# Three batches of the third layer's sums are moved into the last full turn of the middle stage

## The diff under test

In the turn nearly the spread of the first block's factors moves on TensorE from behind the turned matrices to behind the last y product. VectorE normalises batches 0 and 1 and takes the remainder of batch 0 ahead of v_lo(0), takes the remainder of batch 1 and normalises batch 2 behind the diagonals, and takes the remainder of batch 2 behind the metric. ScalarE rounds batches 0 and 1 ahead of the first rounding of v, and batch 2 behind the second. The second round of four squares for the norms moves on ScalarE from the turn nearly into the turn last, behind the scaling of k_l. TensorE makes the squares of three batches in a row at the start of the turn last, before the first crosses; from batch 3 on the order is that of before.

```diff
@@ -1394,10 +1394,12 @@
             A, B, C = ga is not None, g is not None, gp is not None
             last, nearly = C and not B, B and C and not A
             if last:
+                pe.wait_ge(kl_ok, nb)
+                for i in range(AHEAD):
+                    sums.squares(pe, i)
                 for i in range(nb):
-                    if i == 0:
-                        pe.wait_ge(kl_ok, nb)
-                    sums.squares(pe, i)
+                    if i >= AHEAD:
+                        sums.squares(pe, i)
                     for k in (2, 3):
                         if i == TAIL[f"sums_{k}"]:
                             block_sums(k)
@@ -1446,6 +1448,8 @@
                 mprod(1)
             if B:
                 yprod(3)
+            if nearly:
+                spread(0)
             if A:
                 l0(3)
             if B:
@@ -1466,8 +1470,6 @@
             if B:
                 m_g_turned()
                 a_s_turned()
-                if nearly:
-                    spread(0)
                 vprod(3)
                 pe.wait_ge(tg_ok, g + 1)
 
@@ -1569,6 +1571,7 @@
                         sums.high_part(act, i)
                     if i == TAIL["scaled"]:
                         kernel_l_scaled()
+                        square_round(in_loop + 2)
                     if i == TAIL["kt"]:
                         kt_hi()
                     if i in TAIL["norm"]:
@@ -1629,6 +1632,9 @@
                 y_hi(3)
             if rounds:
                 square_round(rounds[0])
+            if nearly:
+                sums.high_part(act, 0)
+                sums.high_part(act, 1)
             if following is not None:
                 xw_hi_(0, following)
             if A:
@@ -1641,6 +1647,8 @@
             if B:
                 less_diagonal()
                 v_hi(1)
+            if nearly:
+                sums.high_part(act, 2)
             if A:
                 ht_hi(0)
                 ht_hi(1)
@@ -1652,11 +1660,6 @@
                 ht_hi(2)
             if B:
                 exp_g()
-            if nearly:
-                sums.high_part(act, 0)
-                square_round(rounds[1])
-                for i in range(1, AHEAD):
-                    sums.high_part(act, i)
             if A:
                 ht_hi(3)
             if B:
@@ -1882,6 +1885,7 @@
                 for i in range(nb):
                     if i >= AHEAD:
                         normalise(i)
+                    if i > AHEAD:
                         sums.low_part(dve, i - 1)
                     if i == TAIL["k_sum"]:
                         kernel_sum()
@@ -1963,11 +1967,21 @@
                 stats_a(3)
             if following is not None:
                 xw_lo_(0, following)
+            if nearly:
+                normalise(0)
+                normalise(1)
+                sums.low_part(dve, 0)
             if B:
                 v_lo(0)
                 diagonals()
+            if nearly:
+                sums.low_part(dve, 1)
+                normalise(2)
+            if B:
                 v_lo(1)
                 metric_l()
+            if nearly:
+                sums.low_part(dve, 2)
             if A:
                 ht_lo(0)
                 ht_lo(1)
@@ -1978,15 +1992,8 @@
             if B:
                 distances()
                 kernel_l()
-            if nearly:
-                normalise(0)
-            if B:
                 kernel_g()
                 coefficients()
-            if nearly:
-                for i in range(1, AHEAD):
-                    normalise(i)
-                    sums.low_part(dve, i - 1)
             if A:
                 ht_lo(3)
             if B:
```

## The computation

```python
x = _layernorm(x + _L0_gnn_ref(x, adj, L0_gnn_bias), axis=-1)
x = _layernorm(x + _L1_gnn_ref(x, adj, L1_gnn_W_lang, ..., L1_gnn_log_sigma), axis=-1)
x = _layernorm(x + _L2_gnn_ref(x, adj, L2_gnn_bias), axis=-1)
x = _layernorm(x + _L3_gnn_ref(x, adj, adj, L3_gnn_bias), axis=-1)
...
def _ada_gcn(xn, weight, bias):            # in _L0_gnn_ref and _L2_gnn_ref
    x_norm = xn / jnp.maximum(jnp.linalg.norm(xn, axis=-1, keepdims=True), 1e-12)
    mean_sim = jnp.einsum('nbl,mbl->nm', x_norm, x_norm) / B
...
def _L1_gnn_ref(h, causal_mask, W_lang, W_grav, W_V, W_O, gate_logit, log_sigma):
    z_l = jnp.einsum('bnd,ed->bne', h, W_lang)
    z_g = jnp.einsum('bnd,ed->bne', h, W_grav)
    v = jnp.einsum('bnd,ed->bne', h, W_V)
...
    K_l = _row_stochastic_causal(A_l, causal_mask)
    K_g = _row_stochastic_causal(A_g, causal_mask)
    K = w_l * K_l + (1.0 - w_l) * K_g
    out = jnp.einsum('bnm,bmd->bnd', K, v)
    return jnp.einsum('bnd,ed->bne', out, W_O)
```

## Baseline

| | before |
|---|---|
| median of three runs | 1502.7 us (1501.88 to 1503.77) |
| the profiled execution's own time | 1497.82 us |
| its span in the trace | 1496.1 us |
| TensorE (PE) busy | 1420.5 us, 95% |
| VectorE (DVE) busy | 1149.1 us, 77% |
| ScalarE (ACT) busy | 840.3 us, 56% |
| GpSimd (POOL) busy | 596.2 us, 40% |
| granted TensorE clock, mean | 0.98 |

### Profiler output for the unedited kernel

The page is one execution under the profiler, slowest core; times in us unless marked ns, Lnnn a source line. Parts: engine busy times, 40 slices in busy tenths (PEclk is TensorE's granted clock), DMA queues, the critical chain, the costliest instruction groups (busy, mean ns, idle before and its releaser), DMA issues. The chain is left out here.

```text
span 1496.1 us, 26700 instructions
## 1 busy us (share of the span) xinstructions
PE 1420.5 (95%) x7544; PEld 1195.5 (80%) x7544; DVE 1149.1 (77%) x2947; ACT 840.3 (56%) x1553; POOL 596.2 (40%) x928
## 2 busy tenths in 40 slices
PE   6998998999999999999999999998998978999996
PEld 5887886788888888888888888887887867777774
DVE  5986996477677766777677766766896996999996
ACT  5754783345444554455544565455554864777775
POOL 5960451111221123323233223333250334999996
PEclk9999998999999999999999999999999997999998
DMA  9801964102221223212231222126501751444442
GB/s 357 303 18 58 395 252 147 58 22 85 77 78 41 84 77 112 97 65 98 77 112 64 84 98 91 73 93 237 198 28 59 232 195 49 147 142 140 147 146 100
DMA packets 87453, 184.59 MB, mean 123 GB/s; under 512 B 9824, under 2 KB 9952, under 8 KB 85856
## 3 DMA queue, kind: packets, MB, share of 16 engines
q1 hardware_dynamic: 87392, 183.87, 35.0%
HBM read 134.02 MB, written 49.81 MB: 123 GB/s over the span
## 5 line engine op out<-in xcount | busy, mean ns | idle before, releaser
L238 PE MATMUL bank<-xn_lo,xn_hi 128*128 128x512 f32 (+1 forms) x640 | 153.7, 372 | 9.0 <-DVE v_lo L1745 5.4
L1330 PE MATMUL bank<-wov,ht_hi 128*128 128x512 f32 x512 | 161.7, 397 | 0.0
L1745 DVE TENSOR_TENSOR y_lo<-bank,y_hi 128x512 fp32r<-128x512 f32 x128 | 84.1, 686 | 87.0 <-ACT y_hi L1477 86.9
L1007 POOL TENSOR_TENSOR rs_a<-ve_a,neghalf 128x1 f32<-128x1 f32 x64 | 40.4, 631 | 272.3 <-DVE nm_a L1001 272.3
L216 ACT ACTIVATE xn_hi<-xn 128x512 fp32r<-128x512 f32 x128 | 80.8, 631 | 99.8 <-DVE xn L209 76.6
L1477 ACT ACTIVATE y_hi<-bank 128x512 fp32r<-128x512 f32 x128 | 72.5, 590 | 105.8 <-PE bank L1303 101.2
L1543 ACT ACTIVATE xo<-xo,nb_b,rs_b 128x512 f32<-128x512 f32 x64 | 52.1, 815 | 133.1 <-POOL nb_b L1009 133.1
L221 DVE TENSOR_TENSOR xn_lo<-xn,xn_hi 128x512 fp32r<-128x512 f32 x128 | 115.4, 902 | 9.3 <-ACT xn_hi L216 9.1
L1707 POOL TENSOR_TENSOR acc<-acc,sq 128x512 f32<-128x512 f32 x56 | 76.5, 1366 | 103.8 <-DVE k_g L1847 86.6
L229 PEld LDWEIGHTS bank<-xn_hi 128*128 128x128 f32 x512 | 96.6, 193 | 19.5 <-ACT xn_hi L216 1.7
L1303 PE MATMUL bank<-ht_hi,u_lang 128*128 128x512 f32 x320 | 109.6, 391 | 1.2 <-issue 1.2
(11 more groups left out here) (270 smaller groups left out, 4104.1 us busy)
## 6 DMA issues: line engine op xcount, KB each, us to landing
stage<-in_x SPq DMA_DIRECT2D x64, 256.0 KB, 2.7
between<-xo SPq DMA_DIRECT2D x64, 256.0 KB, 2.0
xres<-between SPq DMA_DIRECT2D x32, 512.0 KB, 6.0
x_at<-between SPq DMA_DIRECT2D x64, 256.0 KB, 3.0
xin<-between SPq DMA_DIRECT2D x64, 256.0 KB, 2.7
out<-xo SPq DMA_DIRECT2D x64, 256.0 KB, 2.0
stage<-xw_dram SPq DMA_DIRECT2D x62, 256.0 KB, 2.8
xw_dram<-stage SPq DMA_DIRECT2D x58, 256.0 KB, 5.8
```

The lines of the kernel that those rows point to most:

```text
L238: mm = self.nc.tensor.matmul(out, h[:, c * P:(c + 1) * P], l[:, a:b], start=(i == 0 and c != 1), stop=False, skip_group_check=True)
L1330: mm = nc.tensor.matmul(yp[i % 2][:], ht[a][:, c, i, :], wov[b][:, c, :], start=(c == 0 and n == 0), stop=(c == CH - 1 and n == 2))
L1745: nc.vector.tensor_tensor(lo, full, hi.bitcast(F32), ALU.subtract).then_inc(done, 1)
```

## Forecast, written ahead of the run

TensorE was taken to bound the kernel at this seam: 5.39 us of pause plus 0.92 us of slow crosses removed (6.3 us), two waits of 0.5 us given back, net about 5.3 us; forecast 1497.4 us, between 1495.2 and 1500.2.

## Measured

Change in run time: -0.5%.

| | before | after |
|---|---|---|
| median | 1500.76 us (14 runs, 1494.51 to 1503.77) | 1494.07 us (14 runs, 1489.55 to 1496.23) |
| ratio, 95% interval | | 0.995 (0.9939 to 0.9962) |
| the profiled execution's own time | 1497.82 us | 1494.12 us |
| its span | 1496.1 us | 1492.4 us |

The medians lie 6.7 us apart, and the ratio stands for 7.5 us (5.7 to 9.2). Within these 14 runs the kernel before has a median 1.9 us under that of the first three.

A forecast was written before the change was run, and what follows sets the result against it.

The forecast's parts named there:

- The mechanism: At the seam, six VectorE operations move into earlier waits, v_lo comes sooner and TensorE's pause goes; net gain about 5.3 us.
- two terms of its sum: Around the first crosses: 0.92 us removed for slow crosses; given back, perhaps 0.5 us there and 0.5 us before batch 3.
- the pause, and when v's remainder comes: Before the first crosses: 5.39 us of TensorE pause removed, v_lo at about 1029 us instead of 1032.3.
- The feared other side: In the turn: moved remainders take 1.29 us each, TensorE pauses and runs slow, time 1506 us; chance of slower 0.05.
- the slow matmuls: Behind TensorE's pause: first crosses take 2.08 us where later ones take 1.16, so 0.92 us is removed.
- what is given back: On TensorE: perhaps 0.5 us of wait before the first crosses and 0.5 us before batch 3.
- the round of squares: On ScalarE: batch 3's rounding now stands behind four squares (2.17 us), costing 0.5 us of wait before batch 3.

The follow-up runs named there:

- squares alone: The kernel before with only TensorE's squares of three batches put ahead of the first crosses; seam 27.72 us, ratio 0.9984 over 10 executions.
- matmuls in the pause: The kernel before with 20 additional matmuls in TensorE's pause before the first crosses, into a bank nobody reads; 1499.58 us in one execution, seam 28.07 us.

## Afterwards

### Why the prediction missed, though it had the direction and the place right

The time was forecast at 1497.4 us, 5.3 us faster, within 1495.2 to 1500.2 us. It came out at 1494.07 us, 6.7 us faster by the medians and 5.7 to 9.2 us by the ratio's interval. The mechanism was the forecast one; two terms of its sum were mis-sized, one effect of the change was not seen, and the level that it started from was 1.9 us too high.

**The main cause.** The seam is the stretch from the start of the last y remainder of the middle stage to the start of the last group's first l1 product. TensorE no longer waits in its middle, and its clock no longer falls there. Before, it stood still for 5.39 us until the last value remainder of the middle stage was taken on VectorE, and the granted clock of that stretch was 0.69; with the change the pause is 0.31 us and the clock 1.00. The seam took 23.09 us instead of 29.39: 6.30 us less, and the profile shows the 5.1 us between the two executions unchanged from there to the end of the 64 batches. With the change and the kernel that only took v's remainder first timed side by side, the medians lay 4.0 us apart for seams 4.5 us apart, so the whole time agrees with the seam. The pause is firm: in the three kernels that leave VectorE's order as it was (the one before, squares alone, matmuls in the pause) the last value remainder began 21.04, 21.04 and 21.12 us into the seam, and with the change 16.85 us. The clock's fall in the kernel before was seen in its one profiled execution.

**Right: the pause, and when v's remainder comes.** It was forecast at about 1029 us, right behind the coefficients. It started at 1029.30 us, or 1029.30 - 1.19 = 1028.11 when the later entry of that execution into the seam (1.19 us) is taken off. The waits of the turn held the moved work: of 3.49 us of idle time before the first value remainder 1.21 us were left. The feared other side, moved remainders of 1.29 us each and pauses among the value products, did not come: one remainder took 1.26 us beside GpSimd's sums, the other two 0.69, and TensorE had no pause among those products.

**Too small: the clock.** The forecast priced the slow matmuls at 0.92 us, by the first crosses alone (2.08 us against 1.16), and left the squares behind them out of the sum, though it named their 1.27 us. They take 0.74 us at full clock: another 0.53, together 1.45 us, which is also what TensorE's busy time in the seam fell by (23.84 to 22.39 us). With 20 useless matmuls in the pause and the wait left as it was, the crosses took 1.21 us and the squares 0.75, and the seam fell by 1.32 us; traffic was as heavy as before. TensorE: Matmul & The Clock Gate in the Trainium skill (Part 1) describes a clock that is at half rate after idle time and is released by activity. These traces agree, with 0.69 around and behind the pause and 1.00 when it was filled.

**Too large: what is given back.** It was put at 1.0 us, two waits of 0.5. They measured 0.31 us before the first crosses and 0.38 us before batch 3: 0.69 us. With 0.16 us of an earlier wait that also went, the seam is accounted for: 5.39 + 0.16 - 0.69 + 1.45 = 6.31 us, against 6.30 measured.

**Misread: the round of squares.** The forecast took its new place, ahead of batch 3's rounding, for a cost only. More than half of the gain hangs on it. With that round alone put back in the changed kernel, the seam took 26.79 us, 3.70 us more. GpSimd's sums of the round then run beside VectorE's last steps before v's remainder, and three of them took 1.38, 1.10 and 1.12 us instead of 0.29, 0.17 and 0.22; the 2.92 us between are exactly the delay of v's remainder, each of the three ended within 0.2 us of the end of one of GpSimd's additions, and the rest comes from the clock, which fell again behind the 3.22 us of pause. The forecast put v's remainder right behind VectorE's coefficients, but did not ask what the sums that this round sets going do to them; before the change one of these steps took 1.07 us, after it 0.22. SBUF — State Buffer in the Trainium skill (SBUF: two separate sides) tells of a pair of ports that VectorE and GpSimd share as an exclusive lock, held for a whole instruction, against VectorE's operations with two SBUF inputs or in a two-port mode. The traces agree: two operations of 4 to 8 elements per partition took about 1.1 us beside GpSimd's additions (four in 5.54 us), while v's remainder and the normalisation, which read one operand from PSUM, took 0.67 to 0.69 us there too.

**No single part carries it.** Alone on the kernel before, the squares of three batches first won 1.67 us of seam, v's remainder first 1.75, the round's move 1.30; each left another wait in its place (for roundings; for the first batch's remainder and the kernel's sum; for v's remainder). The three add up to 4.72 us of the 6.30, so the parts pay more together. Without the squares of three batches first the whole change lost 0.71 us. What the move of the normalisations alone is worth, or that of the spread, was not tried and stays open.

**The level.** The forecast started from 1502.7 us, the median of three runs; over 14 runs the kernel before has 1500.76 us. From that level the forecast gain of 5.3 us would have given 1495.5 us, inside the range; with the 1.0 us by which the seam's gain was sized too small, 1494.5 us. So of the 3.3 us between forecast and time 1.9 us are the level, 1.0 us the seam, and 0.4 us lie within what executions scatter.

### What to carry to other kernels

When work is moved in a seam, look at what it sets going on other engines: a round of squares on ScalarE starts sums on GpSimd, and those made VectorE's smallest operations 1.1 us long instead of 0.2, just where TensorE waited for them. Price a pause of TensorE by its length and by all slow matmuls behind it, not by the first group. Measure a local change by a local distance in the trace (here it repeated to 0.02 us in the two kernels profiled twice, where whole executions of one kernel lay 5 to 12 us apart), and confirm it by many executions side by side.

### What the runs showed of the hardware that I had not expected

TensorE's clock behind pauses of the same length falls in some executions and stays in others. The wait before the next stage was 3.08 us in all ten profiled executions of this study (eight kernels, two of them profiled twice); in five the four matmuls behind it took 1.08 or 1.09 us, in five 0.63. Each of the two kernels profiled twice showed the same there both times. Ahead of the seam, where all the kernels run the same instructions, the mean clock from 220 to 240 us lay between 0.67 and 1.00 (0.72 and 1.00 in two executions of the kernel with v's remainder first), and the last y remainder began anywhere from 1007.71 to 1015.07 us. That scatter is as large as the effect that was studied. TensorE: Matmul & The Clock Gate in the Trainium skill (Part 1) says of the slow matmuls at a kernel's start that their number varies from run to run of the same kernel. These traces show such a variation in the middle of one. What decides it stays open.

A pause need not be long to matter: with v's remainder first, pauses of 1.30 and 1.6 us left the clock at 1.00 in one execution, where the crosses, squares and crosses behind them took 1.17, 0.74 and 1.21 us. In another the clock fell to 0.89 (1020 to 1030 us), and the same matmuls took 1.31, 1.27 and 2.02 us. The seam was the same, 27.64 and 27.65 us, because the next wait, 1.88 us in the one and 0.51 in the other, took up the difference.
